# Where the transposes of a sandwich kernel land in PSUM, and at which positions they and the FFN groups stand

**Profile.** The page is one execution under the profiler, slowest core; times in us unless marked ns, Lnnn a source line. Parts: engine busy times, 40 slices in busy tenths (PEclk is TensorE's granted clock), DMA queues, the critical chain, the costliest instruction groups (busy, mean ns, idle before and its releaser), DMA issues.

```text
span 1648.4 us, 23010 instructions; the slowest of 8 cores (1645.1 to 1648.4 us)
## 1 busy us (share of the span) xinstructions
PE 1497.0 (91%) x7328; PEld 642.2 (39%) x7328; DVE 814.3 (49%) x1522; ACT 683.5 (41%) x1145; POOL 128.2 (8%) x131
## 2 busy tenths in 40 slices
PE   2566789999999988899999999999999999999998
PEld 0222234444443433344444434434444444444443
DVE  2566666656665655565666656531023333333333
ACT  1344556666666644566666666663400000000000
POOL 2011101101011100101011010010000000000000
PEclk8678889999999999999999999999999999999999
DMA  9952112314434342221213212154055345534521
GB/s 182 169 112 77 39 52 78 103 64 100 118 103 128 90 111 82 93 87 65 78 64 103 77 65 78 52 180 165 1 204 179 106 150 179 179 103 150 178 74 45
DMA packets 35492, 175.67 MB, mean 107 GB/s; under 512 B 3968, under 2 KB 3984, under 8 KB 32048
## 3 DMA queue, kind: packets, MB, share of 16 engines
q1 hardware_dynamic: 31248, 113.78, 19.6%
q0 software_dynamic: 4128, 60.41, 15.2%
HBM read 133.81 MB, written 71.30 MB: 124 GB/s over the span
## 4 chain that ended last, share of the span: by engine, by line
PE 83%; ACT 5%; DVE 4%; issue 3%; ACTq 2%; DMA 2%; DVEq 1%; POOL 1%; POOLq 0%
PE FB L458 24%; PE SS L518 13%; PE YS L518 13%; PE DQ L377 7%; PE YS L421 5%; PE DK L367 4%; PE DK L435 4%; PE SS L400 4%; PE DQ L435 3%; PE DQ L458 3%; ACT sb_hst L571 3%; DMA sb_wq<-wq 2%; ACT sb_E L553 2%; ACTq L528 1%; PE FB L444 1%
## 5 line engine op out<-in xcount | busy, mean ns | idle before, releaser
L458 PE MATMUL FB<-sb_ln3T,sb_w 128*128 128x512 bf16 x1856 | 439.5, 380 | 13.2 <-ACT sb_hst L571 10.6
L553 ACT ACTIVATE sb_E<-SS 128x1024 bf16<-128x1024 f32 x280 | 286.2, 1022 | 112.0 <-PE SS L400 102.0
L458 PEld LDWEIGHTS FB<-sb_ln3T,sb_w 128*128 128x128 bf16 x1856 | 175.5, 98 | 229.5 <-issue 30.6
L571 ACT ACTIVATE sb_hst<-FB,sb_b1f 128x512 bf16<-128x512 f32 x216 | 148.4, 687 | 230.9 <-PE FB L458 230.8
L527 ACT ACTIVATE sb_st<-sb_st,sb_epsc 128x1 f32<-128x1 f32 x128 | 37.0, 289 | 445.9 <-DVE sb_st L797 426.7
L421 PE MATMUL YS<-sb_E,sb_VR 128*128 128x512 bf16 x560 | 159.2, 385 | 5.3 <-DVE sb_yT L702 5.1
L377 PE MATMUL DQ<-sb_wq,sb_lnT 128*128 128x512 bf16 x512 | 125.1, 389 | 8.6 <-DMA sb_wq<-wq 8.6
L400 PE MATMUL SS<-sb_qT,sb_KT 64*128 64x512 bf16 x560 | 112.7, 398 | 19.0 <-ACT sb_E L553 19.0
L792 DVE TENSOR_TENSOR sb_w<-SS,sb_w 128x512 f32<-128x512 f32 x32 | 22.1, 692 | 187.1 <-PE SS L518 187.1
L650 DVE TENSOR_REDUCE sb_st<-sb_sq 128x8 f32<-128x512 bf16 (+1 forms) x96 | 57.0, 593 | 114.6 <-ACT sb_sq L540 114.6
L518 PE MATMUL SS<-sb_w,sb_hb 128*128 128x512 bf16 x512 | 111.8, 379 | 0.9 <-ACT sb_hb L571 0.9
(11 more groups left out here) (80 smaller groups left out, 1474.2 us busy)
## 6 DMA issues: line engine op xcount, KB each, us to landing
hs<-sb_hst SPq DMA_DIRECT2D x56, 512.0 KB, 3.0
sb_xa<-x SPq DMA_DIRECT2D x32, 512.0 KB, 4.7
sb_xr<-x SPq DMA_DIRECT2D x32, 512.0 KB, 5.4
x1s<-sb_xr SPq DMA_DIRECT2D x32, 512.0 KB, 3.7
sb_w<-x1s SPq DMA_DIRECT2D x32, 512.0 KB, 4.2
sb_w<-hs POOLq DMA_DIRECT2D x4, 4096.0 KB, 17.6
y<-sb_w SPq DMA_DIRECT2D x32, 512.0 KB, 2.9
sb_hb<-hs POOLq DMA_DIRECT2D x3, 4096.0 KB, 17.2
```

Source lines behind the costliest of these rows:

```text
L458: ins = e.matmul(f_bank(f)[:, :], w1[:, off:off + 128], ln3T[sup % 2][:, c * 512:(c + 1) * 512], start=(c == 0), stop=(c == 7))
L553: e.activation(E[n % 4][:, :], SS[:, :], AF.Exp, scale=0.125).then_inc(S["a_exp"], 1)
L571: e.activation(dst, f_bank(f)[:, :], AF.Relu, bias=b1f[:, m:m + 1]).then_inc(S["a_f"], 1)
```

**Timings so far.**

| what | value |
|---|---|
| time, median of 3 runs | 1649.31 us (1648.65 to 1650.0) |
| profiled execution's own time | 1649.94 us |
| span of the profile (slowest core) | 1648.4 us |
| TensorE busy | 1497.0 us (91%) |
| VectorE busy | 814.3 us (49%) |
| ScalarE busy | 683.5 us (41%) |
| TensorE's share of the chain that ended last | 83% |

**Task.**

```python
# x: (16, 2048, 1024) f32; 16 heads, 4 key/value heads, window 512, FFN width 4096
def _L0_attn_ref(x, Wq, Wkv, Wproj):
    q = (x @ Wq.T).reshape(B, T, H, d).transpose(0, 2, 1, 3)
    k, v = jnp.split(x @ Wkv.T, 2, axis=2)          # 4 heads each
    q = q / (jnp.linalg.norm(q, axis=-1, keepdims=True) + EPS)
    k = k / (jnp.linalg.norm(k, axis=-1, keepdims=True) + EPS)
    ...                                             # rotary embedding of q and k
    mask = (cols <= rows) & (cols > rows - WINDOW)
    attn = softmax(where(mask, q @ k.T / sqrt(d), -inf))
    return (attn @ v) @ Wproj.T
def _L0_ffn_ref(x, w1, b1, w2, b2):
    return relu(x @ w1 + b1) @ w2 + b2

x = x + _layernorm(_L0_attn_ref(_layernorm(x), Wq, Wkv, Wproj))
x = x + _layernorm(_L0_ffn_ref(_layernorm(x), w1, b1, w2, b2))
```

**Change tried.** The first transposes go through DQ0, the second ones stay in DQ1, and the third ones go through DK. The second ones stand at positions 8 and 9 (7 and 9 before), the third ones at 9 (7 before). FFN groups stand at 0, 1, 2, 4, 6, 7, 8, 9 (1, 2, 3, 4, 5, 6, 8, 9 before), each waiting for the whole four tiles of its rows. At position 6 the second half of the projection stands behind the FFN group. VectorE's `y_out` stands ahead of the other pieces of its position.

```diff
-F_POS = (1, 2, 3, 4, 5, 6, 8, 9)
+F_POS = (0, 1, 2, 4, 6, 7, 8, 9)
...
-        t12 = DQ1[:, :].bitcast(BF16)
-        t3 = FB[:, :].bitcast(BF16)
+        t1_ps = DQ0[:, :].bitcast(BF16)
+        t2_ps = DQ1[:, :].bitcast(BF16)
+        t3_ps = DK[:, :].bitcast(BF16)
...
             def t1(j):
                 e.wait_ge(S["g_ln1"], j + 1)
+
                 if j >= 1:
-                    e.wait_ge(S["v_t2"], 2 * j)
+                    e.wait_ge(S["v_qkn"], 3 * j - 1)
+                if j >= 3:
+                    e.wait_ge(S["v_pj"], 2 * (j - 2))
...
             def kv(j):
                 e.wait_ge(S["v_t1"], j + 1)
+
+                if j >= 4:
+                    e.wait_ge(S["v_t3"], j - 3)
...
             def q(j, half):
...
+                if half == 1 and j >= 1:
+                    e.wait_ge(S["v_t2"], 2 * j)
...
-            def t3_out(j, groups):
+            def t3_out(j):
                 e.wait_ge(S["g_ln3"], j + 1)
-                if groups > 0:
-                    e.wait_ge(S["a_f"], groups)
+
+                e.wait_ge(S["v_pj"], 2 * min(j + 2, NTILES))
+                if j >= 1:
+                    e.wait_ge(S["v_t3"], j)
...
-            def ffn1(f, turned):
+            def ffn1(f):
...
-                e.wait_ge(S["v_t3"], turned)
+                e.wait_ge(S["v_t3"], 4 * (sup + 1))
...
-                if p == 7 and 2 <= i <= NTILES + 1:
-                    t3_out(i - 2, groups_until(i, p))
-                if p in (5, 6) and 1 <= i <= NTILES:
-                    proj(i - 1, p - 5)
-                if p in (7, 9) and j < NTILES:
-                    t2(j, (p - 7) // 2)
+                if p == 5 and 1 <= i <= NTILES:
+                    proj(i - 1, 0)
+                if p in (8, 9) and j < NTILES:
+                    t2(j, p - 8)
+                if p == 9 and 2 <= i <= NTILES + 1:
+                    t3_out(i - 2)
                 f = f_of(i, p)
                 if f is not None:
-
-                    ffn1(f, max(min(i - 1 if p >= 7 else i - 2, NTILES), 0))
+                    ffn1(f)
+                if p == 6 and 1 <= i <= NTILES:
+                    proj(i - 1, 1)
...
-                if p == 7 and 2 <= i <= NTILES + 1:
+                if p in (8, 9) and j < NTILES:
+                    t2_out(j, p - 8)
+                if p == 9 and 2 <= i <= NTILES + 1:
                     t3_out(i - 2)
-                if p in (7, 9) and j < NTILES:
-                    t2_out(j, (p - 7) // 2)
...
+                    if POSITIONS * i + p in ENDED_AT:
+                        y_out(ENDED_AT[POSITIONS * i + p])
                     piece(i, p)
                     if masked and p % 5 == 0:
                         mask(i, s)
-                    if POSITIONS * i + p in ENDED_AT:
-                        y_out(ENDED_AT[POSITIONS * i + p])
```

More of the change, by code:

```diff
@@ L200, in f_of @@
             return 8 * (i - F_LAG) + F_POS.index(p)
-        def groups_until(i, p):
-            return 8 * (i - F_LAG) + sum(q < p for q in F_POS) if i >= F_LAG else 0
         F_TWO = 8 * (NTILES - F_LAG)
@@ L356, in t1 @@
                 if j >= 1:
-                    e.wait_ge(S["v_t2"], 2 * j)
+                    e.wait_ge(S["v_qkn"], 3 * j - 1)
+                if j >= 3:
+                    e.wait_ge(S["v_pj"], 2 * (j - 2))
                 for c in range(8):
-                    ins = e.transpose(t12[:, c * 128:(c + 1) * 128], ln1[:, c * 128:(c + 1) * 128], ident[:])
+                    ins = e.transpose(t1_ps[:, c * 128:(c + 1) * 128], ln1[:, c * 128:(c + 1) * 128], ident[:])
                 ins.then_inc(S["p_t1"], 1)
@@ L388, in t2 @@
                 for n, c in enumerate(cols):
-                    ins = e.transpose(t12[:, n * 128:(n + 1) * 128], qr[:, c * 128:(c + 1) * 128], ident[:])
+                    ins = e.transpose(t2_ps[:, n * 128:(n + 1) * 128], qr[:, c * 128:(c + 1) * 128], ident[:])
                 ins.then_inc(S["p_t2"], 1)
@@ L437, in proj @@
                 ins.then_inc(S["p_pj"], 1)
-            def t3_out(j, groups):
+            def t3_out(j):
                 e.wait_ge(S["g_ln3"], j + 1)
-                if groups > 0:
-                    e.wait_ge(S["a_f"], groups)
+                e.wait_ge(S["v_pj"], 2 * min(j + 2, NTILES))
+                if j >= 1:
+                    e.wait_ge(S["v_t3"], j)
                 for c in range(8):
-                    ins = e.transpose(t3[:, c * 128:(c + 1) * 128], ln3[:, c * 128:(c + 1) * 128], ident[:])
+                    ins = e.transpose(t3_ps[:, c * 128:(c + 1) * 128], ln3[:, c * 128:(c + 1) * 128], ident[:])
                 ins.then_inc(S["p_t3"], 1)
-            def ffn1(f, turned):
+            def ffn1(f):
                 sup, m = f // 32, f % 32
@@ L632, in t1_out @@
                 e.wait_ge(S["p_t1"], j + 1)
-                e.tensor_copy(lnT[:, :], t12[:, :]).then_inc(S["v_t1"], 1)
+                e.tensor_copy(lnT[:, :], t1_ps[:, :]).then_inc(S["v_t1"], 1)
             def values(j):
@@ L682, in t2_out @@
                     o = (j % 6) * 256
-                    e.tensor_copy(KT[:, o:o + 256], t12[:, 512:768])
-                e.tensor_copy(qT[j % 2][:, part * 512:(part + 1) * 512], t12[:, 0:512]).then_inc(S["v_t2"], 1)
+                    e.tensor_copy(KT[:, o:o + 256], t2_ps[:, 512:768])
+                e.tensor_copy(qT[j % 2][:, part * 512:(part + 1) * 512], t2_ps[:, 0:512]).then_inc(S["v_t2"], 1)
             def mask(i, s):
@@ L730, in t3_out @@
                 dst = heads(ln3T[(j // 4) % 2][:], 8)[:, :, (j % 4) * 128:(j % 4) * 128 + 128]
-                e.tensor_copy(dst, heads(t3[:, :], 8)).then_inc(S["v_t3"], 1)
+                e.tensor_copy(dst, heads(t3_ps[:, :], 8)).then_inc(S["v_t3"], 1)
             def piece(i, p):
```

**Forecast.** TensorE was taken to bound the kernel, so only its short waits on ScalarE and VectorE could be won: 30 + 7 - 4 = 33 us saved, giving 1616 us, with a range of 1602 to 1638 us.

**Effect.** The edit saved 1.4% of the run time.

The changed kernel takes 1625.92 us (median of 5), against 1649.31 us; the ratio is 0.9855, with a 95% interval of 0.9842 to 0.9868.

What follows compares the result with a forecast made beforehand.

Steps and rivals of the forecast that it cites:

- The main cause: Steady iterations: third transposes through DK stop waiting for the ReLU emptying FB (13.4 us); the new order spaces FFN groups.
- The waits from 400 to 1,100 us: TensorE's waits: third transposes 13.4 us, scores 11.7 us, FFN groups 9.5 us; 30 of these 34.6 us counted as saved.
- waits are won one for one: On TensorE: each wait removed shortens the time by as much, since the second stage starts when the first product is done.
- The seven microseconds counted as saved before 400 us: First transposes' 17.2 us wait for the query transposes' copy goes, but scores soon need the same copies: 7 us saved.
- The projection's new wait: Projection's wait for normed keys and queries may appear in steady iterations, with no FFN group at positions 3 and 5: 4 us lost.
- The strongest way to the other side: Third transposes wait for the projection's read-out of DK and DQ0; VectorE 2 us later in 32 iterations returns 38 us: 1654 us.

**Why the prediction was right in sign and range, and which steps failed.**

The forecast was 1616 us with a range of 1602 to 1638; the measured time is 1625.92 us, so 23.4 us were saved and not 33.

That the time lies in the range is partly luck, as two errors work against each other. The sum left out a cost of some 24 us, and without that cost the change would have saved some 48 us, more than the 33 us that I added up.

**The main cause holds, and it is larger than its result.** Most of the gain is the other bank of the third transposes (those that feed the FFN; DK instead of FB) and the new FFN positions acting together in iterations with five chunks: each of these takes 32.99 us instead of 34.17, which is 17.5 us of the span (medians over the cores). Neither part that was run without the other does this. The new FFN positions alone took 1701.21 us, since a group then waits 2.2 us for the transposes' copy out of the bank that it shares, and the clock falls behind most of these waits. The banks, transposes and `y_out` as changed but the old FFN positions took 1664.79 us, with full iterations of 34.49 us, since an attend then waits 0.9 us for `y_out` with nothing in front of it. `y_out` moved alone took 1659 us and left the full iteration at 34.16 us; the banks without that move and without the new positions were not run. All of the change but the move of `y_out` took 1617.22 us with full iterations of 33.59 us. So banks and positions carry more than the whole gain by themselves, but in full iterations only half of it: 0.58 us, and the move of `y_out` on top of them the other 0.60 us.

**The waits from 400 to 1,100 us were counted rightly one by one, but not as a sum.** I counted 30 of 34.6 us as saved for the third transposes, the scores and the FFN groups; 3.7 us of those waits are left, so 30.9 us went. But others grew, and all waits in that stretch fell by only 13.7 us, from 42.7 to 29.0 us.

**That waits are won one for one failed.** From tile 12, at about 390 us, to the end the kernel is 20.6 us shorter (medians), where 30 - 4 = 26 us were forecast and the rows of waits fell by 13.7 us. In full iterations the change won more than the rows of waits show, 1.17 us for 0.89 us, as the last section works out.

**The seven microseconds counted as saved before 400 us did not come, since `y_out` was left out.** I reasoned that the first transposes no longer wait for the query copies. They do not, but the stretch to the eighth tile takes 253.2 us instead of 252.9. The sum had no term for `y_out` (VectorE's product that scales an attend's result out of PSUM), which the change puts ahead of VectorE's other pieces. In tiles with fewer than five chunks it holds up copies that TensorE needs next: 4.02 and 3.40 us at the two worst places. With `y_out` ahead in full tiles only, all else as changed, that stretch takes 243.2 us, so the gain is there, 9.7 us, and `y_out` eats it. At the second sequence's start it eats 14.5 us more. That kernel took 1601.76 us (the middle one of three). The move in the short tiles therefore costs 1625.92 - 1601.76 = 24.2 us, half of what the rest of the change wins (1649.31 - 1601.76 = 47.6 us).

**The projection's new wait was undersized.** I gave it 4 us in steady iterations; from 400 to 1,100 us it went from 1.5 to 16.6 us. With an FFN group moved in front of it the wait vanished and the time was 1624.54 us, within the interval of the changed kernel's. That does not show that the wait costs nothing, since in that order a wait of 0.18 us of the moved group and a spacing wider by 0.19 us came in its place. What the wait alone costs stays open.

**The stretch behind the last tiles was covered in part only.** From the last tile's first transposes on, the changed kernel is 7.8 us shorter, most of it by the third transposes' bank: with the old FFN positions and all else as changed this stretch was 4.3 us shorter than before, with the new FFN positions alone 5.9 us longer. My count of waits ended at 1,100 us. Before, the third transposes waited 3.1 us in this stretch for the ReLU out of FB, and FFN groups 2.1 us for the transposes' copy out of it (core 5); both are gone. That not all of the FFN's first product goes through FB shows here too: behind the last scores its groups take FB and a DQ bank in turn.

**The strongest way to the other side did not come.** I feared the third transposes would wait until the projection is read out of PSUM, 6.2 us behind its second half in the kernel before. In the changed kernel the read ends 4.4 us behind it, 2 us ahead of the transposes, and from 400 to 1,100 us these have no wait at all:

```profile
714.10 1.89 PE L441 MATMUL DQ<-sb_wp,sb_yT 128*128 128x512 bf16 x8
...
719.66 0.74 DVE L734 SCALAR_TENSOR_TENSOR sb_xr<-DQ,sb_st,sb_xr 128x512 f32<-128x512 f32 x1
...
722.42 0.61 PE L452 MATMUL DK<-sb_ident,sb_ln 128*128 128x128 bf16 x8
```

What stays open: how much of the loss at the first start is the clock and how much the wait. With `y_out` put back behind, the key/value product at that place still took 3.52 us, against 3.46 us in the changed kernel, and the granted clock was 0.83 from 155 to 165 us, so it falls there without the wait too. At the second sequence's start it took the usual 1.90 us.

**What to carry to other kernels.**

Where every engine walks one fixed order, an operation's place is worth the work that stands between it and what it needs, so price a bank and an order together: here the FFN positions alone made most full iterations 2.8 us longer and the rest of the change without them made them 0.3 us longer, and both together made them 1.2 us shorter. Read each hunk of a diff for each stage: moving `y_out` ahead saved 0.6 us in every full iteration and cost 24 us in the short ones, and the profile of the steady stage shows only the first. Compare stretches over all cores: to tile 8 the eight cores of the kernel before took from 250.7 to 254.1 us, and a single one gave a loss of 4.1 us where the medians give 0.3 us. An in-order queue is read by what stands in front of the item that the bounding engine needs, and by what that item itself waits for.

**What the runs showed of the hardware.**

A short wait of TensorE costs more than its row says. Full iterations of the kernel before show about 1.38 us of waits in three places (0.6 + 0.6 + 0.18), those of the changed one 0.49 us in one place; the difference is 0.89 us, and the iteration is 1.17 us shorter. The starts of the matmuls tell where the rest is, as at the first of the three places:

```profile
833.75 0.59 PE L421 MATMUL YS<-sb_E,sb_VR 128*128 128x512 bf16 x2
834.95 0.39 PE L400 MATMUL SS<-sb_qT,sb_KT 64*128 64x512 bf16 x2 [0.61 <-ACT sb_E L553]
```

In the kernel before, the three places show spacings of 1.20, 1.00 and 0.57 us where 0.53, 0.32 and 0.32 us stand without a wait, so they cost 0.67, 0.68 and 0.25 us. The first half of the projection starts 0.43 us behind the scores, 0.11 us more than usual, with no row at all. That is 1.71 us. In the changed kernel the one place shows 0.83 us for 0.32, which is 0.51 us. The difference, 1.20 us, agrees with the 1.17 us. In the same way the attend's wait of 0.43 us for `y_out` made an iteration 0.60 us longer.

The other way, taking away a wait of 0.5 us by moving a group gave 0.07 us, as a 0.2 us wait and a spacing wider by 0.19 us came instead. The period between marks decides; the sum of idle rows does not.

The same wait did not always cost the same clock. With the new FFN positions alone, a wait of 2.20 us was followed by a granted clock of 0.85 over the next 11 us in one iteration and by 1.00 in the next, and the first was 1.65 us longer.
